# Expert stage: which event lets GpSimd gather the token rows of blocks 4 to 7

## The chip, the cores and the metric

The kernel runs on the 8 cores of one Trainium2 chip. The metric is the device time of one launch in microseconds (us), that of the slowest core. Below, TensorE is PE in the rows, VectorE is DVE, ScalarE is ACT, GpSimd is POOL and SyncE is SP.

## The reference, cut to what matters

Two layers of gated cross-attention, each followed by a feed-forward part, run on 32 x 128 = 4096 tokens of width 128. The change lies in the feed-forward part of the first layer, a mixture of 8 experts of which each token uses its best two:

```python
logits = flat_x @ W_router + b_router
top_vals, top_idx = jax.lax.top_k(logits, TOP_K)          # TOP_K = 2 of 8 experts
...
for e in range(NUM_EXPERTS):
    expert_mask = jnp.any(top_idx == e, axis=-1)
    h = jax.nn.relu(flat_x @ W1[e] + b1[e])                # 128 -> 512
    y = h @ W2[e] + b2[e]                                  # 512 -> 128
    w = router_weights[:, e] * expert_mask.astype(x.dtype)
    final_output = final_output + y * w[:, None]
```

## The kernel before, in words

Every core works through all tokens in this part. During the first attention layer the normalised token rows are stored to `x_rows` in HBM, and each token gets a slot in the list of each of its two experts. The 8192 (token, expert) pairs, sorted by expert, are cut into blocks of 128 rows, each of one expert; with padding at most `BLOCKS = 71`. `order` holds for each block the rows to fetch, `eb` its expert.

The expert stage is one pipeline over the 71 blocks. The order on each engine is written out by hand, and semaphores tie the engines together:

- GpSimd (`gather`, L642 to L651) issues for each block b one indirect DMA that gathers 128 rows of `x_rows` into `Xg[b % NX]`. There are `NX = 4` such buffers, so that gathers 0 to 3 need no buffer to come free. Before gather b >= 4 it waits for `xg_turned` to reach b - 3, which is when TensorE has transposed (turned) block b - 4 and its buffer may be overwritten. `later(eng, sem, value)` is a wait that is left out when the value is not above zero.
- TensorE turns two blocks, `turn_x(0)` and `turn_x(1)`, runs `hidden(0)`, and then repeats for b = 0, 1, ...: `turn_x(b + 2)` (L1254, one transpose), `hidden(b + 1)` (L1265, 8 matmul records in four calls), `outs(b)` (L1276, 8 records).
- ScalarE copies the turned block out of PSUM (`XT`, L867) and does the lower half of the relu (`HT`, L875, `relu_low`).
- VectorE does the upper half of the relu (`relu_high(b)`, L1937, two instructions, of which the second raises `relu_high`), copies the expert's first weights for block b + 2 (`w1_copy`, L1930), and moves the output of block b - 1 out of PSUM (`y_evac`, L1945).
- SyncE stores each output block to `y_rows`.

So `relu_high(b)` comes after `hidden(b)`, which comes after `turn_x(b + 1)` on TensorE. When `relu_high` has reached b - 2, blocks 0 to b - 3 are through their relu, and the buffer of block b - 4 has been read. The second layer's work on GpSimd starts when all 71 outputs are stored.

Of the kernel before, what the change touches and what calls it, by code (L numbers as in the profile page):

```python
# [46 lines left out]
NX, NY, NF, NR = 4, 4, 6, 12  # L47
# [103 lines left out]
def later(eng, sem, value):  # L151

    if value > 0:
        eng.wait_ge(sem, value)


def build(nc, dram, out):

    with ExitStack() as ctx:
# [8 lines left out]
        def sem(name):  # L168
            return ctx.enter_context(nc.semaphore(name))
# [232 lines left out]
        def two(a):  # L402
# [3 lines left out]
        s = {n: sem(n) for n in (  # L406

            "x_loaded0 x_loaded1 x_loaded2 first_loaded small_loaded moe_loaded peer_loaded ctx_loaded0 ctx_loaded1 w1_loaded "
            "consts_set bo_scaled bo_added iota_set wva_set tanh_set "

            "stats_ready statsp_ready mv_ready mvp_ready veps_ready vepsp_ready rstd_ready rstdp_ready xn_ready x_updated "

            "pre_done xk_evac v_proj v_evac v_rest ones_set q_done q_evac kbd_ready s_done smax_ready s_shifted e_ready "
            "pt_done pt_evac pv_done rden_ready o_norm o_turned ot_evac wo_done "
# [124 lines left out]
        def _(pool):  # L539
# [102 lines left out]
            def gather():  # L642

                pool.wait_ge(s["routed"], ORDER)
                for t in range(TILES - NR, TILES):
                    pool.wait_ge(s[f"x_stored{t % NR}"], 16 * (t // NR + 1))
                for b in range(BLOCKS):
                    later(pool, s["xg_turned"], b + 1 - NX)
                    nc.gpsimd.indirect_dma_start(out=Xg[b % NX][:], out_offset=None, in_=x_rows,  # L649
                                                 in_offset=bass.IndirectOffsetOnAxis(ap=order[:, b:b + 1], axis=0))\  # L650
                        .then_inc(s[f"xg_loaded{b % NX}"], 16)  # L651

            for l in range(LAYERS):
# [48 lines left out]
                if l == 0:  # L702
                    for t in sends_at(TILES):
                        send(t)
                        if t == sends_at(TILES)[0]:
                            route_rstd(TILES - 1)
                    for t in sends_at(TILES + 2):
                        send(t)
                    gather()
                else:  # L710
                    for t in range(TILES - CENTRE_LAG, TILES - 1):
                        centre(t)
                    late_rstd(TILES - 1)
                    centre(TILES - 1)
# [1588 lines left out]
```

## Time and profile before

| | us |
|---|---|
| median of 3 runs | 705.21 |
| lowest and highest of them | 704.17, 748.67 |
| time of the profiled execution | 704.45 |
| its span on the slowest core (core 1) | 702.6 |
| spans of the 8 cores | 698.1 to 702.6 |
| TensorE busy on core 1 | 625.0 (89%) |
| VectorE, ScalarE, GpSimd busy on core 1 | 549.2, 436.2, 414.3 |

The time of the profiled execution is 1.85 us above its span. The expert stage is the stretch from about 236 us to about 383 us. Busy shares are averages over the whole launch; what a wait is worth has to be read where it stands.

### The profile page before, as it was taken

How to read it: one execution, taken by the hardware profiler on the slowest of the kernel's cores; microseconds unless marked ns; L12 is line 12 of the kernel's file. 1: busy time of each engine (PE TensorE's matmuls, PEld its weight loads, DVE VectorE, ACT ScalarE, POOL GpSimd, SP SyncE). 2: the span in 40 equal slices, each digit the busy share in tenths (PEclk: the TensorE clock that was granted, in tenths of full speed). 3: DMA queues.
4: the chain of work that ended last, by engine and by line, in shares of the span. 5: the costliest groups of instructions: out<-in, count | busy, mean ns of one | idle time of the engine just before them, and what ended most of it. 6: DMA issues, size and time to landing. Idle time of an engine off the chain costs nothing.

```text
span 702.6 us, 20893 instructions; the slowest of 8 cores (698.1 to 702.6 us)
## 1 busy us (share of the span) xinstructions
PE 625.0 (89%) x6432; PEld 551.9 (79%) x6432; DVE 549.2 (78%) x2111; ACT 436.2 (62%) x1133; POOL 414.3 (59%) x723
## 2 busy tenths in 40 slices
PE   6999999999997499999997499999999999891557
PEld 3888888888885399999997388888888888670456
DVE  3588998999998657666664488899888988469995
ACT  2888888888884144444443188887888888331421
POOL 5344677777789645555550757787788873320714
PEclk9899999999998599999999699999999999996566
DMA  4122223120000122232234212222111110000000
GB/s 89 25 65 84 67 62 98 54 68 17 24 21 12 30 59 72 70 73 73 70 70 43 53 46 71 70 79 75 33 34 32 32 31 5 1 1 0 2 1 16
DMA packets 36095, 32.08 MB, mean 46 GB/s; under 512 B 6944, under 2 KB 29987, under 8 KB 35987
## 3 DMA queue, kind: packets, MB, share of 16 engines
q1 hardware_dynamic: 30672, 21.12, 10.9%
q0 software_dynamic: 4320, 8.86, 6.0%
q8 instruction: 56, 0.92, 0.5%
q10 hardware_dynamic: 995, 0.77, 0.4%
q14 instruction: 52, 0.43, 0.2%
HBM read 23.70 MB, written 7.01 MB: 44 GB/s over the span
## 4 chain that ended last, share of the span: by engine, by line
PE 78%; DVE 12%; issue 3%; POOL 2%; DMA 2%; ACT 1%; another core or an unknown queue 1%; DVEq 0%; POOLq 0%; ACTq 0%
PE S L1023 20%; PE B L1276 8%; PE B L1062 8%; PE S L1265 8%; PE PT L1040 8%; PE B L1056 2%; PE B L1003 2%; PE B L1013 2%; PE B L1078 2%; DVE U L2156 2%; PE B L1004 2%; PE PT L1037 2%; PE B L994 2%; DVE i L2043 2%; PE B L1070 1%
## 5 line engine op out<-in xcount | busy, mean ns | idle before, releaser
L1023 PE MATMUL S<-Kbd,G 128*128 128x308 f32 x512 | 163.3, 443 | 2.8 <-ACT G L780 1.9
L780 ACT ACTIVATE G<-B,bq 32x128 f32<-32x128 f32 x256 | 92.3, 360 | 56.9 <-PE B L1013 52.1
L649 POOL DMA_INDIRECT Xg<-x_rows,order x71 | 72.6, 1023 | 63.8 <-PE PT L1254 57.8
L1521 DVE TENSOR_TENSOR E<-S,mx 128x512 f32<-128x512 f32 (+1 forms) x256 | 108.4, 465 | 0.2
L1023 PEld LDWEIGHTS S<-Kbd,G 128*128 128x128 f32 x512 | 88.9, 193 | 24.1 <-issue 3.7
L1510 DVE TENSOR_REDUCE mx<-S 128x8 f32<-128x616 f32 x128 | 100.0, 781 | 9.8 <-PE S L1023 8.9
L810 ACT ACTIVATE PTs<-PT 128x512 f32<-128x512 f32 (+1 forms) x192 | 93.7, 522 | 4.2 <-PE PT L1040 1.9
L788 ACT ACTIVATE E<-E 128x616 f32<-128x616 f32 x128 | 91.9, 718 | 6.3 <-DVE E L1521 3.3
L620 POOL DMA_INDIRECT YG<-y_rows,slot_i x64 | 63.1, 986 | 30.8 <-DMA y_rows<-ysb 16.1
L1062 PE MATMUL B<-Vbd,PTs 128*64 128x18 f32 x2048 | 79.7, 211 | 0.4 <-ACT PTs L810 0.4
L1265 PE MATMUL S<-XT,w_now 128*128 128x128 f32 x568 | 77.1, 280 | 0.9 <-ACT XT L867 0.5
L1040 PE MATMUL PT<-ident,E 128*128 128x128 f32 x512 | 77.5, 274 | 0.2
L1062 PEld LDWEIGHTS B<-Vbd,PTs 128*64 128x64 f32 x2048 | 70.8, 138 | 8.6 <-ACT PTs L810 0.9
L1276 PE MATMUL B<-w,HT 128*128 x568 | 76.1, 277 | 0.5 <-DVE HT L1937 0.4
L609 POOL TENSOR_TENSOR Kbd<-XK,hmask 128x308 f32<-128x308 f32 x64 | 44.9, 701 | 51.0 <-ACT XK L761 50.9
L1040 PEld LDWEIGHTS PT<-ident,E 128*128 128x128 f32 x512 | 62.0, 141 | 12.9 <-ACT PTs L810 0.9
L1265 PEld LDWEIGHTS S<-XT,w_now 128*128 128x128 f32 x568 | 70.8, 196 | 1.7 <-issue 1.6
L1276 PEld LDWEIGHTS B<-w,HT 128*128 128x128 f32 x568 | 70.0, 194 | 0.9 <-issue 0.9
L1937 DVE TENSOR_SCALAR HT<-S,b1T 128x128 f32<-128x128 f32 x142 | 43.3, 346 | 30.7 <-PE S L1265 14.1
L875 ACT ACTIVATE HT<-S,b1T 128x128 f32<-128x128 f32 x142 | 44.6, 365 | 35.8 <-issue 26.5
L867 ACT ACTIVATE XT<-PT 128x128 f32<-128x128 f32 x71 | 19.7, 278 | 45.5 <-PE PT L1254 45.1
L1930 DVE COPY w_now<-w 128x512 f32 x71 | 30.4, 429 | 21.9 <-issue 21.9
(265 smaller groups left out, 1319.1 us busy)
## 6 DMA issues: line engine op xcount, KB each, us to landing
y_rows<-ysb SPq DMA_DIRECT2D x71, 64.0 KB
w<-in_w SPq DMA_DIRECT2D x16, 256.0 KB, 3.2
ctxT<-in_ctxT SPq DMA_DIRECT2D x64, 58.0 KB, 2.1
X<-in_x SPq DMA_DIRECT2D x8, 256.0 KB, 3.4
x_rows<-shared SPq DMA_DIRECT2D x32, 64.0 KB, 1.9
Xg<-x_rows,order POOLq DMA_INDIRECT x71
YG<-y_rows,slot_i POOLq DMA_INDIRECT x64
wqp<-in_wqp SPq DMA_DIRECT2D x4, 256.0 KB
```

Of the source, the lines that this page charges most:

```text
L620: nc.gpsimd.indirect_dma_start(out=YG[t % NF][:, c, :], out_offset=None, in_=y_rows, in_offset=bass.IndirectOffsetOnAxis(ap=slot_i[:, c * ...
L649: nc.gpsimd.indirect_dma_start(out=Xg[b % NX][:], out_offset=None, in_=x_rows, in_offset=bass.IndirectOffsetOnAxis(ap=order[:, b:b + 1], a ...
L780: cp = nc.scalar.activation(QZ[tile.par][rows, q, :], B6[rows, 0:P], ACT.Identity, bias=bq[l][rows, 0:1])
L788: nc.scalar.activation(e, e, ACT.Exp, scale=SCALE).then_inc(s["e_ready"], 1)
L810: nc.scalar.activation(PTs[q][0:rows, 0:blocks, :], PTB[b][0:rows, 0:blocks * P].rearrange("p (h n) -> p h n", h=blocks), ACT.Copy).then_i ...
L1023: mm = nc.tensor.matmul(SB[b][:, q % 2, 0:QH * LK], QZ[tile.par][:, q, :], Kbd[tile.par][:].rearrange("p h k -> p (h k)"), start=True, sto ...
L1040: tr = nc.tensor.transpose(bank[:, P * j:P * j + P], e[:, q // 2, P * j:P * j + P], ident[:])
L1062: mm = nc.tensor.matmul(B7[m:m + TOKM, cols], pT[:, j, m:m + TOKM], Vmain[tile.par][:, cols], start=(q == 0 and j == 0), stop=(q == 2 and ...
L1265: mm = nc.tensor.matmul([S0, S1][f // 2][:, b % 2, P * (f % 2):P * (f % 2) + P], w1_now[b % 2][:, P * f:P * f + P], XT[b % 2][:], start=Tr ...
L1276: mm = nc.tensor.matmul([B6, B7][b % 2][:, 0:D], HT[b % 2][:, f, :], w2[:].rearrange("p e f d -> p (e f d)")[:, bass.ds(e * DFF + f * D, D ...
L1510: nc.vector.tensor_reduce(m.rearrange("p (q h) -> p q h", q=2), sc, AX.X, ALU.max).then_inc(s["smax_ready"], 1)
L1521: sub = nc.vector.tensor_tensor(e, sc[:, :, :, k0:k1], mq[:, :, :, None].to_broadcast([P, 2, QH, k1 - k0]), ALU.subtract)
```

## The change

Gathers 4 to 7 get another wait: instead of `xg_turned` at 1, 2, 3, 4 they wait for `relu_high` at 2, 3, 4, 5, which is VectorE's relu of blocks 1, 2, 3, 4. Gathers 0 to 3 still wait for nothing of the pipeline, gathers 8 to 70 still for `xg_turned`. No instruction that works is added, removed or moved.

```diff
                 for b in range(BLOCKS):
-                    later(pool, s["xg_turned"], b + 1 - NX)
+                    if NX <= b < 2 * NX:
+                        pool.wait_ge(s["relu_high"], b + 2 - NX)
+                    else:
+                        later(pool, s["xg_turned"], b + 1 - NX)
                     nc.gpsimd.indirect_dma_start(out=Xg[b % NX][:], out_offset=None, in_=x_rows,
                                                  in_offset=bass.IndirectOffsetOnAxis(ap=order[:, b:b + 1], axis=0))\
                         .then_inc(s[f"xg_loaded{b % NX}"], 16)
```

GpSimd's instructions at the start of the expert stage, with their waits, before:

```order
L441 TENSOR_SCALAR pos_hot<-iota_h,place 128x128
L442 TENSOR_SCALAR row_hot<-iota_h,place,cst 128x40
L649 DMA Xg<-x_rows,order 128x128 x3
L649 DMA Xg<-x_rows,order 128x128 [waits xg_turned] x67
L620 DMA YG<-y_rows,slot_i 128x128 [waits y_stored1,y_stored0,y_stored2,y_stored3,routed]
```

The same place of the changed kernel:

```order
L441 TENSOR_SCALAR pos_hot<-iota_h,place 128x128
L442 TENSOR_SCALAR row_hot<-iota_h,place,cst 128x40
L652 DMA Xg<-x_rows,order 128x128 x3
L652 DMA Xg<-x_rows,order 128x128 [waits relu_high] x4
L652 DMA Xg<-x_rows,order 128x128 [waits xg_turned] x63
L620 DMA YG<-y_rows,slot_i 128x128 [waits y_stored1,y_stored0,y_stored2,y_stored3,routed]
```

(The first gather, which stands between the second row and the third with its wait for the routing and the stores to `x_rows`, is the same in both.) Four of the 67 gathers that waited for the turn now wait for the relu.

## Rows read from the trace of the kernel before

**Rows 1.** Spans of the cores: span and mean granted clock of TensorE.

```profile
core 1: 702.6 us, clock 0.930
...
core 4: 702.5 us, clock 0.925
...
core 7: 698.1 us, clock 0.932
```

**Rows 2.** The costliest groups (page), and busy time per engine, core 1, 262 to 383.

```profile
L649 POOL DMA_INDIRECT Xg<-x_rows,order x71 | 72.6, 1023 | 63.8 <-PE PT L1254 57.8
...
262.00:383.00 121.00, 118.72 (x1049) 117.15 (x1047) 78.11 (x258) 55.37 (x184) 57.57 (x57) 1.00 0.39 67
```

**Rows 3.** Timeline of GpSimd, core 1: start, length, operation, idle before and releaser.

```profile
237.98 0.95 POOL L649 DMA_INDIRECT Xg<-x_rows,order  x1 [0.26 <-issue]
...
241.62 0.95 POOL L649 DMA_INDIRECT Xg<-x_rows,order  x1 [0.27 <-issue]
...
247.17 0.94 POOL L649 DMA_INDIRECT Xg<-x_rows,order  x1 [2.11 <-PE PT L1254]
249.33 1.02 POOL L649 DMA_INDIRECT Xg<-x_rows,order  x1 [1.22 <-PE PT L1254]
251.51 1.03 POOL L649 DMA_INDIRECT Xg<-x_rows,order  x1 [1.16 <-PE PT L1254]
```

**Rows 4.** Timeline of TensorE, core 1, start of the stage.

```profile
240.55 0.48 PE L1254 MATMUL PT<-ident,Xg 128*128 128x128 f32 x1 [0.78 <-DMA Xg<-x_rows,order]
240.82 1.92 PE L1265 MATMUL S<-XT,w_now 128*128 128x128 f32 x8
...
245.79 0.27 PE L1254 MATMUL PT<-ident,Xg 128*128 128x128 f32 x1
...
247.80 1.15 PE L1276 MATMUL B<-w,HT 128*128 x8 [0.84 <-DVE HT L1937]
248.79 0.27 PE L1254 MATMUL PT<-ident,Xg 128*128 128x128 f32 x1
...
250.96 0.27 PE L1254 MATMUL PT<-ident,Xg 128*128 128x128 f32 x1
...
254.76 0.27 PE L1254 MATMUL PT<-ident,Xg 128*128 128x128 f32 x1
```

**Rows 5.** Timeline of VectorE, core 1, start of the stage.

```profile
246.94 0.61 DVE L1937 TENSOR_SCALAR HT<-S,b1T 128x128 f32<-128x128 f32 x2 [2.69 <-remote]
...
248.48 0.59 DVE L1937 TENSOR_SCALAR HT<-S,b1T 128x128 f32<-128x128 f32 x2
...
252.30 0.61 DVE L1937 TENSOR_SCALAR HT<-S,b1T 128x128 f32<-128x128 f32 x2 [0.38 <-PE S L1265]
253.19 0.43 DVE L1930 COPY w_now<-w 128x512 f32 x1 [0.28 <-issue]
```

**Rows 6.** Timeline of TensorE, core 4.

```profile
250.33 0.27 PE L1254 MATMUL PT<-ident,Xg 128*128 128x128 f32 x1
...
252.22 0.27 PE L1254 MATMUL PT<-ident,Xg 128*128 128x128 f32 x1
...
256.01 0.27 PE L1254 MATMUL PT<-ident,Xg 128*128 128x128 f32 x1
```

**Rows 7.** Timeline of VectorE, core 4.

```profile
246.94 0.61 DVE L1937 TENSOR_SCALAR HT<-S,b1T 128x128 f32<-128x128 f32 x2 [0.58 <-PE S L1265]
...
249.76 0.61 DVE L1937 TENSOR_SCALAR HT<-S,b1T 128x128 f32<-128x128 f32 x2 [0.84 <-PE S L1265]
```

**Rows 8.** Busy time, core 1: PE, PEld, DVE, ACT, POOL, granted clock, DMA share, GB/s.

```profile
216.00:220.00 4.00, 2.68 (x50) 2.42 (x50) 3.20 (x20) 1.68 (x5) 4.00 (x9) 1.00 0.06 16
220.00:224.00 4.00, 1.93 (x17) 1.58 (x17) 2.15 (x11) 0.52 (x2) 3.92 (x9) 0.69 0.00 0
```

**Rows 9.** Timelines, core 1: the last gather but one, and its turn.

```profile
365.48 1.03 POOL L649 DMA_INDIRECT Xg<-x_rows,order  x1 [0.86 <-PE PT L1254]
...
374.32 0.33 PE L1254 MATMUL PT<-ident,Xg 128*128 128x128 f32 x1 [0.67 <-DMA Xg<-x_rows,order]
```

## The prediction

> **What bounds the kernel now.** I read the spans of the cores first: they lie within 4.5 us of each other, and the slowest are core 1 with 702.6 us and core 4 with 702.5 us [rows 1], so a cost has to be worked out for both. Then the page's groups: GpSimd is idle 63.8 us before its gathers, nearly all of it until TensorE has turned a block [rows 2]. That idle time costs nothing while the rows arrive before TensorE wants them, and the busy times say that they do: TensorE is busy 118.72 of 121 us in the rest of the stage, at the full clock [rows 2]. The expert stage is bound by TensorE, and a delay of its next instruction is not made up for later in the stage.
>
> Then the timelines of the start. I number the turns T0 to T70 and the gathers G0 to G70. On core 1, T1 begins at 240.55, T3 at 245.79, T4 at 248.79, T5 at 250.96 and T7 at 254.76 [rows 4]. From T5 to T7 that is 1.90 us per block. G4 was issued at 241.62, G7 at 247.17, G8 at 249.33, G9 at 251.51 [rows 3]. So G4 had 7.2 us until T4, and G7 had 7.6 us until T7. The question is how long a gather takes, since the change gives that lead away. G1 was issued at 237.98, and T1 was waiting for just that DMA when it began at 240.55 [rows 3, 4]: 2.57 us from the start of the issue to the turn. That is my price of a landing.
>
> **The change, part by part.** One wait goes for each of G4 to G7 and another comes. The removed waits give TensorE nothing, as every gather's landing was covered. The new waits are at GpSimd's head; behind them on its queue stand only the later gathers, and for these TensorE waits. Three quantities carry the sum:
>
> - A block's relu ends 1.95 us after the turn that precedes its hidden layer: T5 begins at 250.96, and VectorE's relu of block 4 runs from 252.30 for 0.61 us, to 252.91 [rows 4, 5]. (TensorE runs hidden(b + 1) right behind turn(b + 2), so relu_high(4) follows T5, and relu_high(3) follows T4.)
> - From the releasing instruction's end to GpSimd's issue: 0.27 us (T4 ends at 249.06, G8 begins at 249.33) [rows 3, 4].
> - Issue to turn: 2.57 us, as above.
>
> So where a gather waits for the relu, the turn of block b + 2 cannot begin earlier than 1.95 + 0.27 + 2.57 = 4.79 us after turn b, against 2 x 1.90 = 3.80 us at which TensorE could do it. Each pair of blocks loses 0.99 us in each of two interleaved chains (T4 to T6, T5 to T7), and before that G4 and G5 start late.
>
> **Core 1.** The relu of block 1 ends at 246.94 + 0.61 = 247.55 [rows 5]. G4 begins at 247.82 (241.62 before) and T4 at 250.39 (248.79 before, +1.60). The relu of block 2 ends at 249.07 [rows 5], G5 begins at 249.34 and could be turned at 251.91; TensorE is free for it 1.90 us after T4, at 252.29 (before 250.96). T6 = 250.39 + 4.79 = 255.18. T7 = the later of 255.18 + 1.90 and 252.29 + 4.79, both 257.08. Before it was 254.76 [rows 4]: **+2.32 us**.
>
> **Core 4.** Its relu of block 1 ends at 247.55 and that of block 2 at 250.37 [rows 7]; its turns T4, T5, T7 began at 250.33, 252.22, 256.01 [rows 6]. T4 = 247.82 + 2.57 = 250.39 (+0.06); T5 = 250.37 + 0.27 + 2.57 = 253.21 (+0.99); T7 = 253.21 + 4.79 = 258.00: **+1.99 us**. Here nothing is late at first and the chain alone makes the cost.
>
> **After T7.** G8 waits for T4, long past, and is issued behind G7 on GpSimd: on core 1 G7 begins at 257.08 - 2.57 = 254.51, G8 one issue (1.02 + 0.27) later at 255.80, landed by 258.37, ahead of T8 at 257.08 + 1.90 = 258.98. So the cost stops there, and all that follows is later by the same amount.
>
> **A second, small term.** VectorE copies the next weights 0.28 us behind each relu, for 0.43 us [rows 5], and the released gather now begins at the same moment. An issue in the running pipeline takes 1.02 to 1.03 us against 0.94 to 0.95 for those at the start [rows 3]. I charge 0.09 us for each of the two gathers on the chain, 0.18 us: core 1 comes to +2.50, core 4 to +2.17. The Trainium skill ("SBUF — State Buffer", SBUF: two separate sides) says that VectorE in its two-port modes and GpSimd lock each other out of a shared pair of ports for a whole instruction; by that rule as its worst case a gather would wait out the whole copy. With the 0.43 us of the copy in place of 0.09 the sum on core 1 would be 3.18 us and not 2.50; the trace's issues beside such copies bear out the small value.
>
> **The landing's bounds.** Stores of the outputs run beside G4 to G7, and not beside G1; the trace shows no turn that waits for a gather in that stretch. From below I take 2.57 - 0.2. From above there is one turn that waits for its gather later: block 69, issued at 365.48, turned at 374.32 [rows 9], 8.84 us. I stay with 2.57, since G1 is issued less than 10 us before the gathers in question, and block 69 is one of the last, past the lists of most experts, where padding is fetched.
>
> **The sum.** Cores 1 and 4 stand at 702.6 and 702.5 [rows 1]; the slowest becomes 702.6 + 2.50 = 705.1, and the profiled execution's time 704.45 + 2.50 = 706.95. That execution's 704.45, the lowest run's 704.17 and the median of 705.21 average 704.6; on that level I predict 704.6 + 2.5 = **707.1 us**, +0.35%. A measurement of this kernel tells about 2% (14 us) from no change, so this counts as within 2%.
>
> **Rivals.**
>
> *The late signals go away (smaller cost).* On core 1 VectorE's relu of block 1 began 2.69 us after its last work, "remote" [rows 5], although hidden(1), two hidden layers of 1.92 us after 240.82, was done at about 244.66, and TensorE stood idle 0.84 us for it [rows 4]; on core 4 the same wait was 0.58 us [rows 7]. If the seven gathers issued early cause that lateness, the change takes three of them away and VectorE comes at once. Then core 1's relu of block 1 ends some 0.8 us after the hidden layer (an estimate: 0.61 us of relu and a short way), at 245.44, T4 = 248.28, T6 = 253.07, T5 = 245.79 + 4.79 = 250.58, T7 = 255.37: +0.61 only. But core 4 had no such wait and still pays 2.17: 704.45 + 2.1 = 706.5. Against a real gain: the most that can be won is the 0.84 us of idle, and the chain takes it back. Chance 0.14.
>
> *TensorE's clock falls (slower).* The change puts idle gaps into TensorE's start: by the sums above 1.60 us before T4 and 0.99 us before T6 on core 1, 0.92 us before T5 and T7 on core 4. At the lower of its two levels (1.2 GHz) everything takes about twice the 1.90 us per block; the hidden layer of 1.92 us [rows 4] is one at that level. If the clock fell for three blocks, that would be 5.7 us on top: 704.6 + 2.5 + 5.7 = 712.8. It decides if the granted clock leaves 1.00 between 250 and 260 us. Against: from 216 to 220 us TensorE was busy only 2.68 of 4 us and the clock stayed at 1.00; it fell after 1.93 of 4 [rows 8], and the gaps here leave it busy in about 74% of 248 to 258 (2.6 us idle of 10). The Trainium skill ("TensorE: Matmul & The Clock Gate", HAM oscillation — how this bites in real kernels) warns of just this case, waits for DMAs between short groups of matmuls that send the clock to half each time. By that rule the time would be the 712.8 above. Chance 0.08.
>
> *The landing is as slow as block 69's (slower by 2%).* With 8.84 us: T4 = 247.82 + 8.84 = 256.66, T5 = 258.56, T7 = 258.56 + 1.95 + 0.27 + 8.84 = 269.62, +14.9 us: 719.5, just past 2%. It decides from landings of about 8.4 us each. Only the end of the stage shows such a one. Chance 0.02.
>
> *The gather is hidden all the same (no change).* This holds if the landing takes under 3.80 - 1.95 - 0.27 = 1.58 us, or if the waits are past before GpSimd gets there. G1 took 2.57, and on core 1 the relu of block 1 ends 5.9 us after G4's old issue. Chance 0.04: 704.6.
>
> **How the numbers follow.** My forecast 0.72, with its bounds: landings of 2.37 instead of 2.57 take 0.4 off, landings of 3.0 add 0.9, the port's worst case adds 0.7, and medians differ among themselves by about 1 us. That spans 705.5 to 709.5. The range has to take in the smaller cost (706.5) and, at its ends, no change and most of the clock's case: 704.2 to 711.5. Faster by over 2%: 0.01; within: 0.97; slower: 0.02.
>
> **What would show it.** On every core G4 begins about 0.3 us behind the end of relu_high(1), at 247 to 250 us, and GpSimd's idle before four gathers is released by VectorE's relu. At least two of T4 to T7 begin with a wait for the gather's DMA, T5 to T7 lies near 4.8 us, T7 to T8 at 1.90 again. The granted clock stays 1.00 from 250 on. I am wrong if those turns wait for nothing (landing under 1.6 us), if T5 to T7 is over 6 us (slow landing), if the clock falls, or if the relu of block 1 on core 1 comes without its 2.69 us wait.

## The result and the profile after

The changed kernel takes **710.35 us** (median of 7 runs, 708.76 to 721.61), the kernel before 704.69 (median of 7, 703.75 to 748.67). The ratio is 1.0077, 95% interval 1.0056 to 1.0097: slower by 5.4 us (0.0077 x 704.69), within 2%. The forecast was 707.1, range 704.2 to 711.5. The sign and the range hold, but the cost is twice the 2.5 us forecast, and that factor is what the experiments are about. The bounds of the forecast itself were 705.5 to 709.5, and 710.35 lies above them; it is inside the range only through the room left there for a falling clock. (The medians and extremes contain every run; the ratios leave disturbed runs out.)

All cores are later than in [rows 1], those of one die most. Spans after:

```profile
core 1: 703.0 us, clock 0.930
...
core 4: 707.5 us, clock 0.925
...
core 6: 707.9 us, clock 0.930
```

The page's group of the gathers, against the first of [rows 2]. Columns: busy and mean ns, then GpSimd's idle time before them. It has 5.5 us more, and of what ended it less is TensorE (51.2 against 57.8 us):

```profile
L652 POOL DMA_INDIRECT Xg<-x_rows,order x71 | 72.3, 1018 | 69.3 <-PE PT L1257 51.2
```

GpSimd on core 1, the answer to [rows 3] (G1, then G4 to G8; lines are 3 further down):

```profile
238.21 0.94 POOL L652 DMA_INDIRECT Xg<-x_rows,order  x1 [0.27 <-issue]
...
245.93 0.94 POOL L652 DMA_INDIRECT Xg<-x_rows,order  x1 [4.35 <-DVE HT L1940]
248.19 0.94 POOL L652 DMA_INDIRECT Xg<-x_rows,order  x1 [1.32 <-DVE HT L1940]
251.49 0.94 POOL L652 DMA_INDIRECT Xg<-x_rows,order  x1 [2.35 <-DVE HT L1940]
253.77 0.94 POOL L652 DMA_INDIRECT Xg<-x_rows,order  x1 [1.34 <-DVE HT L1940]
254.98 0.94 POOL L652 DMA_INDIRECT Xg<-x_rows,order  x1 [0.27 <-PE PT L1257]
```

G4 to G7 are released by VectorE's relu (HT), each 0.27 us behind its end, as forecast. TensorE on core 1, T4 to T7 and the hidden layers (L1268) behind them, against [rows 4]:

```profile
248.47 0.33 PE L1257 MATMUL PT<-ident,Xg 128*128 128x128 f32 x1 [0.42 <-DMA Xg<-x_rows,order]
249.31 1.13 PE L1268 MATMUL S<-XT,w_now 128*128 128x128 f32 x8 [0.51 <-ACT XT L870]
...
251.17 0.27 PE L1257 MATMUL PT<-ident,Xg 128*128 128x128 f32 x1
...
254.52 0.33 PE L1257 MATMUL PT<-ident,Xg 128*128 128x128 f32 x1 [0.91 <-DMA Xg<-x_rows,order]
255.31 1.13 PE L1268 MATMUL S<-XT,w_now 128*128 128x128 f32 x8 [0.46 <-ACT XT L870]
...
257.17 0.27 PE L1257 MATMUL PT<-ident,Xg 128*128 128x128 f32 x1
```

T4 and T6 wait for their gathers. From T4 to T6 there are 6.05 us and from T5 to T7 6.00; the forecast was 4.79. Two things in these rows are new. After a turn that waited, the hidden layer begins 0.84 or 0.79 us behind it, not 0.11 (T5 of [rows 4] begins at 250.96, the layer behind it at 251.07). And T6 comes 3.03 us behind G6, while T4 came 2.54 behind G4. VectorE on core 1 (relu of blocks 1 and 3, the second with the copy behind it; compare [rows 5]):

```profile
245.05 0.61 DVE L1940 TENSOR_SCALAR HT<-S,b1T 128x128 f32<-128x128 f32 x2 [0.69 <-PE S L1268]
...
250.60 0.61 DVE L1940 TENSOR_SCALAR HT<-S,b1T 128x128 f32<-128x128 f32 x2 [1.75 <-PE S L1268]
251.50 0.44 DVE L1933 COPY w_now<-w 128x512 f32 x1 [0.28 <-issue]
```

The relu that follows T4 ends at 251.21, 2.74 us behind it (forecast 1.95). The relu of block 1 waits 0.69 us and not 2.69: on this core the late signals are gone from this place. In this profile they stand elsewhere. On core 4, GpSimd and TensorE later in the stage, the latter against [rows 6]:

```profile
261.68 0.94 POOL L652 DMA_INDIRECT Xg<-x_rows,order  x1 [1.50 <-remote]
```

```profile
257.51 1.13 PE L1268 MATMUL S<-XT,w_now 128*128 128x128 f32 x8 [0.41 <-issue]
...
259.48 1.06 PE L1268 MATMUL S<-XT,w_now 128*128 128x128 f32 x8
262.26 1.15 PE L1279 MATMUL B<-w,HT 128*128 x8 [1.73 <-issue]
...
263.63 1.85 PE L1268 MATMUL S<-XT,w_now 128*128 128x128 f32 x8
265.27 1.91 PE L1279 MATMUL B<-w,HT 128*128 x8
```

VectorE there, the relu that hidden(6) was to release, the layer that begins at 257.51 and is done at about 258.6 ([rows 7] before):

```profile
261.45 0.61 DVE L1940 TENSOR_SCALAR HT<-S,b1T 128x128 f32<-128x128 f32 x2 [3.68 <-PE S L1268]
```

The signal reaches VectorE some 2.8 us after the work it stands for (261.45 against 258.6), TensorE is idle 1.73 us for it, and then two steps take 1.85 and 1.91 us instead of 1.06: the lower clock. The columns of the next row are those of [rows 8], core 4; 8 us at a granted 0.80:

```profile
264.00:272.00 8.00, 8.00 (x59) 8.00 (x59) 5.36 (x19) 2.77 (x10) 3.27 (x4) 0.80 0.24 58
```

I cut each core's stage at its turns (us, worked out from the turns' rows; 1.90 us per block is the pace of a stage in which nothing waits):

| | T3 to T7 | T7 to T8 | T8 to T12 | T12 to T64 |
|---|---|---|---|---|
| before, cores 0 to 3 | 8.12 to 8.97 | 1.90 | 7.58 | 98.8 |
| before, cores 4 to 7 | 7.67 to 7.79 | 1.90 | 7.58 | 98.8 |
| after, cores 0 to 3 | 10.48 to 11.19 | 1.95 to 2.50 | 7.59 to 8.17 | 98.8 |
| after, cores 4 to 7 | 10.52 to 10.82 | 2.07 to 2.57 | 9.16 to 11.59 | 98.8 |

So there are two costs. Core by core, T3 to T7 is 1.8 to 3.1 us longer on every core, and T7 to T8 another 0.05 to 0.67 us, as the hidden layer behind T7 too begins 0.3 to 0.7 us late. Together that is 2.3 to 3.4 us up to T8. Between T8 and T12 come 1.6 to 4.0 us more on the cores of one die.

### The profile page after: what moved, and what is told of

Read it like the earlier page. It is cut to its first block, busy times and chain, and to the rows that moved or that the text cites. A ratio compares the mean times of both kernels' runs of the same rounds, so it can differ in the third digit from the quotient of the medians.

```text
span 707.9 us, 20893 instructions; the slowest of 8 cores (703.0 to 707.9 us)
## 1 busy us (share of the span) xinstructions
PE 625.8 (88%) x6432; PEld 552.3 (78%) x6432; DVE 550.9 (78%) x2111; ACT 435.7 (62%) x1133; POOL 414.7 (59%) x723
## 4 chain that ended last, share of the span: by engine, by line
PE 76%; DVE 13%; issue 3%; POOL 3%; DMA 3%; ACT 1%; another core or an unknown queue 0%; DVEq 0%; POOLq 0%; ACTq 0%
PE S L1026 19%; PE S L1268 9%; PE B L1279 8%; PE B L1065 8%; PE PT L1043 7%; PE B L1059 2%; PE B L1006 2%; DMA Xg<-x_rows,order 2%; PE B L1081 2%; PE B L1016 2%; DVE U L2159 2%; PE B L1007 2%; PE PT L1040 2%; PE B L997 2%; DVE i L2046 2%
## 5 line engine op out<-in xcount | busy, mean ns | idle before, releaser
L652 POOL DMA_INDIRECT Xg<-x_rows,order x71 | 72.3, 1018 | 69.3 <-PE PT L1257 51.2
L1268 PE MATMUL S<-XT,w_now 128*128 128x128 f32 x568 | 78.3, 282 | 2.6 <-ACT XT L870 1.7
L1268 PEld LDWEIGHTS S<-XT,w_now 128*128 128x128 f32 x568 | 71.5, 198 | 4.2 <-issue 3.6
L1043 PEld LDWEIGHTS PT<-ident,E 128*128 128x128 f32 x512 | 62.2, 142 | 12.7 <-ACT PTs L813 0.9
L870 ACT ACTIVATE XT<-PT 128x128 f32<-128x128 f32 x71 | 19.7, 278 | 51.2 <-PE PT L1257 48.0
```

What stands on the lines that cost most here:

```text
L1043: tr = nc.tensor.transpose(bank[:, P * j:P * j + P], e[:, q // 2, P * j:P * j + P], ident[:])
L1268: mm = nc.tensor.matmul([S0, S1][f // 2][:, b % 2, P * (f % 2):P * (f % 2) + P], w1_now[b % 2][:, P * f:P * f + P], XT[b % 2][:], start=Tr ...
```

## The experiments

Each lists the ratio to the kernel before on the same chip, with its interval. The changed kernel is the base unless another is named.

**e4, the changed kernel once more.** No edit.

> The changed kernel once more, on the same chip as the three others. 709 to 711, +0.8%. In its profile T3 to T7 is 10.5 to 11.2 us on every core again. Theory L (the late signals at 257 to 262 us on one die belong to the change): they show again after T7 on the same four cores and T8 to T12 takes 9 to 11.6 us there. Theory C (chance, as the kernel before had such an event at 244 to 249 us on the other die): they are elsewhere or absent.

710.26 us, 1.0072 [1.0038, 1.0107]. The chain's cost repeats (T3 to T7 10.6 to 11.3 us on six cores). After T8 the late signals are now on cores 0, 1 and 3, the other die, with 9.7 to 10.0 us from T8 to T12. On the two cores left, 2 and 4, T3 to T7 is 12.9 and 13.3 us, and T7 comes 5.2 and 5.6 us behind G7. So they belong to no particular cores. On one chip, though, it is mostly the same die that is longer, in the kernel before too (on this chip cores 0 to 3 in 20 of 27 runs before and in 10 of 11 of e4).

**e1, the register read ahead of the turn.** Between `turn_x(b + 2)` and `hidden(b + 1)` stands `load_expert(b + 1)`, TensorE's read of the expert's number into a register, which I had not priced.

```diff
                     for b in range(BLOCKS):
+                        if b + 1 < BLOCKS:
+                            load_expert(b + 1)
                         if b + 2 < BLOCKS:
                             turn_x(b + 2)
                         if b + 1 < BLOCKS:
-                            load_expert(b + 1)
                             hidden(b + 1)
```

> The changed kernel, with one edit: TensorE reads the expert number of block b + 1 into its register ahead of turn b + 2 instead of behind it. Theory R (register read exposed): when a turn has to wait for its rows, TensorE's queue has run dry, and the read that stands behind the turn comes on top, so that the hidden layer begins 0.75 to 0.84 us after the turn instead of 0.11. With the read ahead of the wait this gap falls to 0.35 us or less, T3 to T7 falls from 10.5 to 11.2 us to about 9.7, and the time is 1 to 1.5 us below the changed kernel: about 708.5. Theory X (the hidden layer waits for ScalarE's copy of the turned block, as the releaser in the trace says): the edit changes nothing, gaps stay at 0.75, time 710.

709.11 us, 1.0055 [1.0026, 1.0083]. TensorE of e1, core 0: T5 waits for its gather, and the hidden layer follows after 0.16 us instead of 0.84:

```profile
251.43 0.33 PE L1257 MATMUL PT<-ident,Xg 128*128 128x128 f32 x1 [0.83 <-DMA Xg<-x_rows,order]
251.59 1.06 PE L1268 MATMUL S<-XT,w_now 128*128 128x128 f32 x8
```

T3 to T7 is 9.73 to 10.21 us on cores 4 to 7; cores 0 and 2 have the late signals behind T8, and on cores 1 and 3 T3 to T7 is 12.7 and 11.8 us. The time is 1.2 us below e4's, less than the two intervals are wide; what shows the cause is the gap. It is the read: a blocked turn exposes it, and a running pipeline hides it.

**e2, the same edit in the kernel before.**

> The kernel before, with the same edit alone. Theory R: its turns wait for rows only at T0, T1 and near the end (T69), so the gain is at most 1 us: 703.7 to 704.7. Theory X: 704.7.

705.14 us, 0.998 [0.9958, 1.0003]. Nothing clear of noise is to be had where nothing waits.

**e3, the same wait one block earlier.**

```diff
-                        pool.wait_ge(s["relu_high"], b + 2 - NX)
+                        pool.wait_ge(s["relu_high"], b + 1 - NX)
```

> Gathers 4 to 7 wait for the relu of blocks 0 to 3, one block earlier than in the changed kernel. From a turn to the turn three blocks later TensorE needs 5.7 us; the way through relu and gather is 4.8 us by the terms of the prediction, and 6.0 us by the trace of the changed kernel. By the prediction's terms nothing is late and the time is that of the kernel before, 704.7. With 6.0 us it is late by 0.3 us per step at most, and by nothing once the turns do not wait: 704.7 to 705.5. If on the other hand the cost of the change came from the gathers standing in a row behind one another after T7 (the late signals), it would stay at some 707 or more.

707.51 us, 1.0023 [1.0, 1.0045]. T3 to T7 falls to 7.8 to 8.7 us, the level of the kernel before, although the gathers still wait for VectorE. It is the lead that costs, not the engine waited for. What is left of the time, which is above the 704.7 to 705.5 expected, comes from one die: cores 0 to 3 take 2.9 to 4.1 us from T7 to T8 (1.90 on the others), with late signals there. That is what the expectation had named as the sign of the other reading, that a row of gathers behind G7 costs time of its own; e7 comes back to it.

**e5 and e6, the wait on every block from 4 on**, without and with the edit of e1 (`if NX <= b:`). 67 gathers on the chain make the pace itself visible.

> Gathers 4 to 70 all wait for the relu of the block three before, so that the price of the new wait is paid in the whole stage and can be read as a pace. By the prediction's terms (turn to end of relu 1.95, to the issue 0.27, landing 2.57: 4.79 us for two blocks) the 67 blocks take 160 us instead of 127 and the time is 738. By what the changed kernel's trace shows (a late turn's hidden layer begins 0.75 us after it, landing 3.0: some 5.9 us for two blocks) they take 198 us and the time is 775.

> The same with TensorE's register read ahead of the turn. Theory R: each late turn gives back the 0.6 us that e1 took from its gap (0.75 to 0.16), so two blocks take some 5.3 us if one of the two turns waits, and the time is 20 us below e5's: about 755. If both turns wait and both gaps lie on the same way, 2 x 0.6 per pair: 735.

e5: 775.18 us, 1.0989 [1.096, 1.1018]. e6: 750.35, 1.0635 [1.0607, 1.0663]. The read alone is worth 24.8 us here. The waiting turns of both give the terms one by one. From turn to the end of the relu: 2.65 to 2.70 us in e5, 2.01 in e6 (medians of each core; forecast 1.95). From issue to turn: median 2.60 to 2.66, but a quarter above 2.7 to 3.3, up to 4.7. Two blocks of e6 take 4.9 to 5.0 us in the median of each core (forecast 4.79) and 5.1 to 5.2 in the mean. TensorE and GpSimd of e6, core 4:

```profile
295.50 0.33 PE L1257 MATMUL PT<-ident,Xg 128*128 128x128 f32 x1 [0.84 <-DMA Xg<-x_rows,order]
...
300.43 0.33 PE L1257 MATMUL PT<-ident,Xg 128*128 128x128 f32 x1 [0.88 <-DMA Xg<-x_rows,order]
```

```profile
292.92 0.94 POOL L652 DMA_INDIRECT Xg<-x_rows,order  x1 [2.73 <-DVE HT L1941]
...
297.77 0.94 POOL L652 DMA_INDIRECT Xg<-x_rows,order  x1 [2.02 <-DVE HT L1941]
```

4.93 us between the turns, and 2.58 and 2.66 from issue to turn. So the structure of the sum is right, and the spread of the landings is what remains.

**e8, the wait on G4 and G5 alone.**

```diff
-                    if NX <= b < 2 * NX:
+                    if NX <= b < NX + 2:
```

> Only gathers 4 and 5 wait for the relu (of blocks 1 and 2); 6 and 7 wait for the turns of blocks 2 and 3 as before. The price is then that of the first late pair: T5 is 1.0 to 1.6 us late, T6 and T7 follow at 1.90. T3 to T7 is 8.7 to 9.3 us against 10.5 to 11.3 with all four and 7.7 with none, and the time is half way: 706 to 707.5. By the prediction's terms it would be 1.0 to 1.6 us above the kernel before.

707.34 us, 1.0043 [1.0018, 1.0068]. T3 to T7 is 9.27 to 9.68 us on cores 0 to 3, above the 8.7 to 9.3 expected by up to 0.4 us. On cores 4 to 7 it is 10.4 to 11.6 us, with the late signals already there. Half of the waits, about half of the cost.

**e7, late signals and the burst of gathers.** The kernel before issues seven gathers back to back. Here the kernel before spaces them: each of G4 to G15 waits for the turn two blocks before its own.

```diff
                 for b in range(BLOCKS):
-                    later(pool, s["xg_turned"], b + 1 - NX)
+                    if NX <= b < 4 * NX:
+                        pool.wait_ge(s["xg_turned"], b - 1)
+                    else:
+                        later(pool, s["xg_turned"], b + 1 - NX)
```

> The kernel before, but gathers 4 to 15 wait for the turn two blocks before (b - 2) and not four before, so that no more than four gathers are ever issued back to back in the first 30 us, while a gather still has 3.8 us until its turn. Theory B (the event in which TensorE's signals reach the other engines 2 to 3 us late, seen in all six profiles so far on the four cores of one die, comes with rows of five or more gathers issued back to back): no such event on any core between 240 and 265 us, T3 to T7 is 7.7 us on all eight, and the time is that of the kernel before or up to 1 us less. Theory C (the event has nothing to do with the gathers): it is there again, on one die, and the time is 704.7 to 706. If the landing exceeded 3.5 us, turns would wait and each cost some 0.5 us.

708.53 us, 1.0053 [1.0027, 1.0079]: slower, not faster. The late signals stay, now on cores 4 to 7 at about 270 us. ScalarE of e7, core 4, and GpSimd just before:

```profile
270.36 0.28 ACT L870 ACTIVATE XT<-PT 128x128 f32<-128x128 f32 x1 [3.02 <-remote]
```

```profile
266.01 1.09 POOL L652 DMA_INDIRECT Xg<-x_rows,order  x1 [0.93 <-PE PT L1257]
267.40 0.94 POOL L652 DMA_INDIRECT Xg<-x_rows,order  x1 [0.30 <-issue]
268.65 0.95 POOL L652 DMA_INDIRECT Xg<-x_rows,order  x1 [0.30 <-issue]
```

The first seven gathers in a row are not what it takes. But e7 does not clear the row of gathers: it has moved it. From G16 on the old wait, for the turn four blocks before, is long past, and GpSimd catches up: G15 to G17 at least are issued 1.2 to 1.4 us apart on every core, at 266 to 274 us, and the late signals come right behind. So it is in every profile taken: the row G1 to G6 and late signals at 244 to 249 us in the kernel before, a row from G7 on in the changed kernel and its variants, from G5 on in e8 (248 to 258 us, late signals at 254 to 257). In e5 and e6, where each gather from G4 on waits for its own relu, there is no such row and there are no late signals. That the row causes them is not shown: only some of the cores that have a row are late, and no run takes the row away and keeps all else.

e7 also costs something without late signals. On all eight cores T6 to T7 takes 2.5 to 2.6 us and not 1.90: G6 is issued only 3.25 to 3.47 us before T6, and the register read behind T6 is exposed (on core 0 the hidden layer begins 0.67 us behind it). Most cores lose time in the same way near blocks 8 and 13 to 15, and T12 to T64 is 1.0 to 1.4 us above 98.8 on cores 0 to 3, which are not late.

**e9, are the stores what slows G6?** SyncE holds the first stores back until block 3 is evacuated.

```diff
-                        sp.wait_ge(s["y_evac"], b + 1)
+                        sp.wait_ge(s["y_evac"], max(b + 1, 4))
```

> The changed kernel, but SyncE holds the stores of blocks 0 to 2 back until block 3 is evacuated too, so that only the gathers 6 and 7 are left with late or no company: no store runs beside G4, G5 and the first part of G6. In the changed kernel, and in its repetition, the turn that waits for G4 begins 2.5 to 2.7 us behind the issue (as predicted), but T6 2.9 to 3.2 us behind G6. Theory S (the stores of the outputs, which begin just then, slow the gather's rows): T6 comes about 2.6 us behind G6 on undisturbed cores, T4 to T6 falls from 6.0 to about 5.6, T3 to T7 from 10.7 to about 10.3, and the time by 0.4 us, which a median can't tell. Theory N (it has nothing to do with the stores): T6 stays at 2.9 to 3.2 us behind G6 on all cores, and T3 to T7 at 10.5 to 11.2. Both expect the time at 709 to 711 us, since the four stores held are wanted by nobody before block 7.

710.05 us, 1.0081 [1.0057, 1.0105]. The edit does hold the stores: on core 3 the first is issued at 256.08 us, behind T6, against 247.90 in the changed kernel. T6 stays 2.83 to 2.92 us behind G6 on cores 0, 2 and 3 and 3.3 to 3.85 on the others. The stores are not what makes it 3.0. (Cores 0 and 1 of this profile are 11 to 14 us longer than the others, but that time is lost from T8 on, behind the rows read here.)

**e10 and e11, empty slots.** In e5 and e6 the long landings stand at the same blocks: on core 0 of both kernels blocks 6, 14, 26, 35 and 41, with 3.0 to 4.2 us. By the reference's inputs the experts have 7, 8, 12, 9, 6, 7, 9 and 10 blocks, so these are the last blocks of experts 0 to 4. They have 63, 89, 82, 72 and 111 empty slots, which all fetch one row. Over all cores of both runs the turns that waited for these five came 3.1 to 3.8 us behind the issue in the median. The last blocks of experts 5, 6 and 7 have 48, 9 and 38 empty slots and took 3.9 (five readings), 2.6 and 2.75 us. The three blocks 68 to 70 are all empty: 4.5, 5.8 and 4.5 us.

```diff
+                    c = 7 if b == 6 else b
                     nc.gpsimd.indirect_dma_start(out=Xg[b % NX][:], out_offset=None, in_=x_rows,
-                                                 in_offset=bass.IndirectOffsetOnAxis(ap=order[:, b:b + 1], axis=0))\
+                                                 in_offset=bass.IndirectOffsetOnAxis(ap=order[:, c:c + 1], axis=0))\
```

That is e10; e11 has `c = 69 if b == 4 else b`.

> The changed kernel, but gather 6 fetches the rows of block 7, so that block 6 is worked out on another block's tokens (a part of the output is another one; the work is the same). By the reference's inputs the blocks per expert are 7, 8, 12, 9, 6, 7, 9, 10: block 6 is the last of expert 0, with 65 tokens and 63 empty slots, which all fetch one and the same row. Theory P (the empty slots make the landing long: in the runs with the wait on every block the long landings, 3.0 to 4.2 us, stand at blocks 6, 14, 26, 35 and 41, the last ones of their experts): T6 comes 2.5 to 2.7 us behind G6 in place of 2.9 to 3.2, T4 to T6 falls from 6.0 to 5.6, T3 to T7 from 10.7 to 10.3 on cores whose signals are not late. Theory Q (the place in the stream makes it, four gathers into the stage): T6 stays at 2.9 to 3.2 us. Time by both 709 to 711 us.

> The changed kernel, but gather 4 fetches by the list of block 69, whose 128 slots are all empty and fetch one and the same row (block 4's part of the output is another one; the work is the same). Theory P: the landing of G4 goes from 2.5 to between 4 and 6.5 us (what turns 68 to 70 waited in the runs with the wait on every block), T4 comes 1.5 to 4 us later, and the time is 711.5 to 714 us. Theory Q (only the end of the stage is slow): T4 stays 2.5 to 2.7 us behind G4 and the time at 709 to 711 us.

e10: 710.27 us, 1.0071 [1.0052, 1.0091]. T6 comes 2.52 to 2.73 us behind G6 on all eight cores, and T4 to T6 falls to 5.4 to 5.7 us. e11: 712.11, 1.0104 [1.0071, 1.0138], and T4 comes 3.5 to 5.2 us behind G4. TensorE and GpSimd of e11, core 1, 4.00 us apart:

```profile
251.34 0.33 PE L1258 MATMUL PT<-ident,Xg 128*128 128x128 f32 x1 [1.56 <-DMA Xg<-x_rows,order]
```

```profile
247.34 0.94 POOL L653 DMA_INDIRECT Xg<-x_rows,order  x1 [4.99 <-DVE HT L1941]
```

A gather's landing depends on its list. Full lists take 2.6 us in the median, and a list with many slots on one row is slow also where a full one was fast: 3.5 to 5.2 us at block 4. Empty slots are not all there is to it: in e5 and e6 eight or more turns each waited 3.2 us in the median for blocks 19, 25, 60 and 65, whose lists are full.

**e12, both terms set back**: the edits of e1 and e10 together.

> The changed kernel with both mis-sized terms set back to what the prediction put in: the read of the next block's expert stands ahead of the turn, and gather 6 fetches by the full list of block 7 (block 6 then works on another block's tokens). If the register read and block 6's empty slots are all that the prediction's 4.79 us per two blocks left out, T5 to T7 and T4 to T6 are 4.8 to 4.9 us on cores whose signals are not late (5.9 to 6.0 in the changed kernel), T3 to T7 9.3 to 9.8 (10.5 to 11.2 there), and the time lies 2.5 us above the kernel before plus what late signals add, 1 to 2 us: 707.2 to 709. If something else is left, T5 to T7 is above 5.1 us there.

710.16 us, 1.0068 [1.0048, 1.0087]. The pace is the forecast one. TensorE of e12, core 1, T4 to T7:

```profile
247.75 0.33 PE L1258 MATMUL PT<-ident,Xg 128*128 128x128 f32 x1 [0.60 <-DMA Xg<-x_rows,order]
...
249.83 0.33 PE L1258 MATMUL PT<-ident,Xg 128*128 128x128 f32 x1
...
252.65 0.33 PE L1258 MATMUL PT<-ident,Xg 128*128 128x128 f32 x1 [0.70 <-DMA Xg<-x_rows,order]
...
254.62 0.33 PE L1258 MATMUL PT<-ident,Xg 128*128 128x128 f32 x1
```

T4 to T6 4.90 us, T5 to T7 4.79; T3 to T7 is 9.62 to 9.89 on cores 0, 1, 2 and 6. Cores 3, 4, 5 and 7 have 10.8 to 11.6: there T7 comes 3.5 to 4.5 us behind G7, whose list is full. This is not explained; e1, e4 and e9 have such a T7 too. And the time missed its 707.2 to 709. The spans of every run say where it went. The table takes for each run the mean span of its shorter and of its longer die, and its longest span, and gives the difference of the medians to the kernel before on the same chip:

| | shorter die | longer die | slowest core |
|---|---|---|---|
| e4 changed kernel | +3.9 | +4.7 | +5.0 |
| e1 read first | +2.5 | +4.0 | +3.9 |
| e8 G4, G5 only | +0.8 | +2.6 | +2.9 |
| e3 one block earlier | 0.0 | +2.5 | +2.1 |
| e12 both terms back | +0.9 | +4.4 | +5.1 |
| e10 gather 6 full | +4.2 | +4.9 | +5.5 |
| e7 spaced, no relu wait | +2.3 | +3.6 | +4.1 |

From e4 over e1 to e12 and e3 the shorter die comes down as the chain's terms go, in order if not in size (e10's 0.4 us does not show in it, and e7's 2.3 us come from the exposed reads told above). The longer one, which has the late signals, hardly comes down, and the metric is that of the slowest core. In e12 cores 0 to 3 were the longer die in all ten runs, and in its profile all four have late signals (on core 1 the relu at 261.56 us waits 1.64 us for a signal of TensorE).

## Why the prediction was right in sign and short in size

- **The place and the mechanism of the chain: right.** The four gathers wait for VectorE's relu, T4 to T7 are late on all cores, nothing is won back up to T64, and a wait one block earlier (e3) takes the chain's cost away.
- **Release to issue, 0.27 us: right**, on each of the four (core 1).
- **Turn to end of relu, 1.95 us: mis-sized, 2.65 to 2.75 behind T4 and T6.** I took it from a turn that waited for nothing [rows 4, 5]. Behind a turn that waits, TensorE's register read is exposed for 0.6 us. e1 and e6 put it back to 2.01.
- **Landing, 2.57 us: right for full lists, mis-sized for block 6, 3.0.** The upper bound, block 69 with 8.84 us [rows 9], was ascribed to padding, and in part rightly: an all-empty list takes 3.5 to 5.2 us at block 4 (e11), and at block 69 itself 3.8 to 7.3 in e5 and e6; what the rest of the 8.84 is stays open. But padding does not wait for the end of the stage: every expert's last block has some, and block 6 is the first. With both terms a pair takes 5.5 to 6.1 us and not 4.79, and T3 to T7 costs 1.8 to 3.1. That block 6 is slow by its list is shown by e10.
- **The 0.18 us for the issue beside the copy: did not show.** On core 1 G5 is issued at 248.19 beside the copy at 248.22 and takes 0.94 us like all of G4 to G7, and the copies beside them take 0.43 to 0.44 us. The prediction's worst case of 0.43 us per copy did not show in either.
- **T7 on core 1: right by luck.** The sum had it at 257.08, and it came at 257.17. But the relu of block 1 was done at 245.66 and not at 247.55, so that G4 began 1.89 us earlier than the sum has it, and the slower pair used that up.
- **After T7 all as before: wrong, and on the die with the late signals it is the larger miss.** T7 to T8 is up to 0.67 us longer. The rival "the late signals go away" was right on core 1 up to T4 (its missing 2.69 us wait was also named as a sign of being wrong), and wrong in its reading. They occur at another time on one of the dies. In the kernel before they fell at 244 to 249 us and cost 0.3 to 1.2 us between T3 and T7. After the change they fall at 257 to 262 us and cost 1.6 to 4.0. One reading is that the change has spent the lead that absorbed them; that is argued, not shown. What causes them is open. The rival's condition, gathers issued early and in a row, is not refuted: such a row stands ahead of the late signals in every profile that has them, and neither stands in e5 and e6 (see e7).
- **The clock rival: partly.** In the stretch with the waits (248 to 256) the granted clock stayed 1.00 on cores 1 and 4, with TensorE busy 5.54 and 6.45 of 8 us, so the gather waits did not lower it. It fell after the late signals' idle time: 0.80 over 264 to 272 on core 4. In e6, where 33 to 41 turns of each core waited for a gather, it was 0.98 to 1.00 on all cores from 250 to 430 us. The Trainium skill ("TensorE: Matmul & The Clock Gate", HAM oscillation — how this bites in real kernels) describes waits for DMAs that send the clock down. The traces agree for some of the longer waits: in e1, core 1, TensorE waits 2.12 us for G6, and the granted clock is 0.67 from 256 to 260 us. Behind such a wait of 2.12 us in e12, core 5, the hidden layer still takes 1.06 us, and behind the 0.4 to 0.9 us of the changed kernel's core 1 the clock stayed at 1.00.

The forecast of 707.1 thus took 2.5 for a cost that is made of 2.3 to 3.4 us up to T8 and of 1.6 to 4.0 on one die, which was in no term. The range held by luck: its upper end was there for the clock's fall in the stretch with the waits, which did not come.

## What to carry to other kernels

Price a new wait with durations taken behind a blocked instruction, not from a running queue: whatever stands between the blocked instruction and the next one (here a register read, 0.6 us) comes into the open. Ask which data makes a transfer slow, and whether such data stands in the stretch of the change. And a lead that looks unused may be what absorbs late signals (argued here, not shown): in a metric of the slowest core, what is given up is paid where one die is late.

## What the runs showed of the hardware that I had not expected

- TensorE's read of a number into a register costs nothing in a running queue (e2: 0.998) and 0.6 us behind a blocked instruction (e1: 0.16 us against 0.84 from turn to hidden layer).
- A 128-row gather of 64 KB is mostly usable 2.5 to 2.7 us after its issue with a full list, 2.9 to 3.1 with 63 slots on one row (block 6 of the changed kernel), and 3.5 to 5.2 with all 128 on one row (e11).
- In every profile but those of e5 and e6 TensorE's signals reach the other engines up to 3 us late, mostly on cores of one die (2.8 us on core 4 of the changed kernel, 257 to 262 us). They come during or right behind a row of gathers issued 1.2 to 1.4 us apart. On the longer die this costs 1.6 to 4.0 us in the changed kernel. What causes it is open.
